# Four buffers for normed rows, another order of the first loads and of the row stores, and the attention weights split in the last expert

## The chip, the cores and the metric

The kernel runs on one core of a Trainium2 chip: TensorE (PE), VectorE (DVE), ScalarE (ACT), GpSimd (POOL) and SyncE (SP, which here only issues DMAs), and 16 DMA engines. The metric is device time in microseconds.

## What is computed

x has 4 batches of 1024 tokens by 256. Three steps follow each other, each with a residual: half a mixture of experts (8 experts, 2 choices for each token, 512 slots for each expert and choice), attention with 16 heads, and half the mixture again.

```python
x = x + 0.5 * _L0_ffn_ref(_layernorm(x), router_w, w1, w2, bias)
x = x + _L0_attn_ref(_layernorm(x), wq, bq, wk, bk, wv, bv, wo, bo)
x = x + 0.5 * _L0_ffn_ref(_layernorm(x), router_w, w1, w2, bias)
# _L0_ffn_ref: scores = softmax(xf @ router_w); top_k(scores, 2); for k in (0, 1):
#   xe = rows of the tokens whose choice k is the expert, at most 512, zeros behind them
#   h = gelu(xe @ w1); ye = h @ w2; out[token] += ye * weight of choice k
```

## The kernel before

Each engine has its own hand-written program; semaphores join them. The change touches the first step, which has two stages.

**Routing**, once for each batch b of 1024 tokens (8 tiles of 128). VectorE takes statistics (`stats_dve`, L266 and L270), GpSimd raises the variance to -1/2 (`norm_pool`, L284 and L286), VectorE writes normed rows into a buffer (`norm_dve`, L276 and L278). TensorE transposes them (L292), ScalarE and VectorE write the high and low part of the transposed rows (L298, L304), TensorE computes logits (L313, L315), VectorE picks two experts (`choice_dve`) and a slot in the row buffer for each choice (`slot_dve`, L370 to L403). Then GpSimd stores the rows by `route_pool` (L412): 16 indirect DMAs for a batch, 8 tiles for choice 0 and then 8 for choice 1, into `expert_rows` in DRAM. That buffer, of 8192 slots of 259 numbers, is first filled with zeros by 16 DMAs of 518 KB (L1289): slots of choice 0 lie in the first half, those of choice 1 in the second. Normed rows have two buffers, `XN` and `A`, used in turn: batch b + 2 is written when all stores of batch b have landed (semaphore `sent`). `A` holds the attention weights first, which ScalarE and VectorE split into `WH` and `WL` (L1365, L1405) ahead of all routing.

**Experts**. For each expert and choice (`block_pe`), TensorE runs 8 up products (L478) and, two behind, 8 down products (L491); it transposes the rows of the block that comes next (`xe_pe`, L452) after the fourth up product. SyncE loads rows into `XR` (`row_sync`, L429). For expert 0 it does so when the stores of choice k of all four batches have landed (`scattered0`, `scattered1`); then it stores x to `token_sum` (L693, four DMAs of 1 MB) and loads the weights of expert 1 (L424, L425) and its rows. ScalarE applies the gelu (L522) and, in the block of choice 1, splits the next expert's weights; ahead of that block's first gelu it waits for them (`w_in`). VectorE splits each hidden block (L563, L565) and, ahead of expert 0, the low parts of its weights (L584, L587) and adds the bias to x (`start_dve`, L678). GpSimd adds results to `token_sum` (L647), once the x stores have landed.

## Time and profile before

| | us |
|---|---|
| median of 3 runs (lowest, highest) | 1796.1 (1793.99, 1799.91) |
| the profiled execution | 1794.92 |
| its span | 1793.1 |
| TensorE busy | 1516.4, 85% of the span |
| VectorE, ScalarE, GpSimd busy | 1112.8, 786.2, 722.0 |

Busy time is a sum over stages that differ. The page cuts the span into 40 slices of 44.8 us and gives each engine's busy share in tenths; the first slices show the routing stage, from the fourth on the experts. A timeline row gives start, duration, engine, line, tiles, count and the idle time before it with what ended it. A DMA issue has a duration on its queue and a time to landing.

### The profile page before, as it was taken

To read this page: it belongs to the slowest core of one execution; us is meant where nothing else is said; L and a number is where in the kernel's file an instruction comes from. 1 tells how busy PE (TensorE), PEld (TensorE's weight loads), DVE (VectorE), ACT (ScalarE), POOL (GpSimd) and SP (SyncE) were. 2 spreads that over 40 slices of the span, in tenths; PEclk is the share of its full clock that TensorE was granted. 3 is DMA by queue.
4 is the path that set the end of the run, shared out by engine and by line. 5 is a ranking of instruction groups with operands and counts; after the bars stand their busy time and mean duration, and the time that the engine had idled before them with its cause. 6 is when DMAs were issued, how large, how long until landed. Compare 5 with 4: busy or idle time off the path is not lost. (4 is left out here: it accounts for less than half of the span.)

```text
span 1793.1 us, 31511 instructions
## 1 busy us (share of the span) xinstructions
PE 1516.4 (85%) x10048; PEld 1088.7 (61%) x10048; DVE 1112.8 (62%) x2539; ACT 786.2 (44%) x1690; POOL 722.0 (40%) x629
## 2 busy tenths in 40 slices
PE   2427999999983789999988998999963999999996
PEld 2416888888972334435544554444432888888895
DVE  4573555555534868778987799777634654455552
ACT  1112444444421155665655566656542344444441
POOL 1673555555525303401350336030133455555562
PEclk9958999999996689999989999999985999999998
DMA  9327333433214401221122312231112433333441
GB/s 328 135 89 220 90 94 94 94 72 86 48 22 143 123 27 32 90 73 38 46 64 63 105 35 70 74 109 48 33 47 94 118 94 94 91 88 91 94 92 64
DMA packets 129706, 157.35 MB, mean 88 GB/s; under 512 B 15419, under 2 KB 118405, under 8 KB 129488
## 3 DMA queue, kind: packets, MB, share of 16 engines
q1 hardware_dynamic: 105408, 122.33, 21.6%
q0 software_dynamic: 24192, 33.69, 9.8%
q8 instruction: 56, 0.92, 0.2%
q14 instruction: 50, 0.41, 0.1%
HBM read 92.45 MB, written 68.85 MB: 90 GB/s over the span
## 5 line engine op out<-in xcount | busy, mean ns | idle before, releaser
L990 ACT ACTIVATE PR<-bank 128x512 f32<-128x512 f32 (+3 forms) x768 | 350.6, 491 | 224.9 <-PE bank L980 166.6
L930 DVE TENSOR_REDUCE MX<-bank 128x1 f32<-128x512 f32 (+3 forms) x608 | 366.0, 654 | 85.0 <-PE bank L919 52.4
L647 POOL DMA_INDIRECT token_sum<-YS,GOAL x120 | 203.2, 1693 | 318.7 <-ACT YS L538 268.9
L563 DVE CAST HH<-GE 128x512 fp32r<-128x512 f32 x256 | 117.4, 459 | 330.7 <-ACT GE L522 327.7
L491 PE MATMUL bank<-W2H,HH 128*128 128x256 f32 x1024 | 291.5, 285 | 17.5 <-DVE HL L565 17.5
L522 ACT ACTIVATE GE<-bank 128x512 f32<-128x512 f32 x256 | 152.4, 600 | 336.4 <-PE bank L478 319.2
L491 PE MATMUL bank<-W2L,HH 128*128 128x256 f32 x1024 | 290.5, 284 | 0.0
L491 PE MATMUL bank<-W2H,HL 128*128 128x256 f32 x1024 | 289.6, 283 | 0.0
L977 PE MATMUL bank<-STQ,STK 99*128 99x512 bf16 (+3 forms) x768 | 250.6, 338 | 20.5 <-ACT PR L990 12.9
L915 PE MATMUL bank<-STK,STQ 96*128 96x512 bf16 (+3 forms) x768 | 238.6, 348 | 20.6 <-DVE MX L930 15.2
L491 PEld LDWEIGHTS bank<-W2H,HH 128*128 128x128 f32 x1024 | 193.9, 189 | 31.4 <-issue 18.3
L491 PEld LDWEIGHTS bank<-W2H,HL 128*128 128x128 f32 x1024 | 193.6, 189 | 7.5
L565 DVE TENSOR_TENSOR HL<-GE,HH 128x512 fp32r<-128x512 f32 x256 | 189.3, 740 | 8.8
L491 PEld LDWEIGHTS bank<-W2L,HH 128*128 128x128 f32 x1024 | 193.5, 189 | 0.0
L915 PEld LDWEIGHTS bank<-STK,STQ 96*128 96x128 bf16 x768 | 68.6, 100 | 176.2 <-DVE MX L930 104.1
L412 POOL DMA_INDIRECT expert_rows<-XN,SLT x96 | 96.6, 1006 | 196.0 <-DVE XN L403 154.5
L1005 PE MATMUL bank<-PR,V 128*32 128x512 f32 (+3 forms) x1536 | 170.4, 517 | 0.5 <-ACT PR L990 0.5
L478 PE MATMUL bank<-XEH,W1H 128*128 128x512 f32 x512 | 165.4, 404 | 3.4 <-DVE XEL L463 3.4
L478 PE MATMUL bank<-XEL,W1H 128*128 128x512 f32 x512 | 162.3, 398 | 0.0
L478 PE MATMUL bank<-XEH,W1L 128*128 128x512 f32 x512 | 161.0, 395 | 0.0
L977 PEld LDWEIGHTS bank<-STQ,STK 99*128 99x128 bf16 x768 | 76.2, 100 | 114.7 <-ACT PR L990 68.7
L587 POOL TENSOR_TENSOR W2L<-WRAW,W2H 128x256 fp32r<-128x256 f32 x112 | 105.6, 943 | 39.2 <-ACT W2H L511 39.2
(144 smaller groups left out, 2350.7 us busy)
## 6 DMA issues: line engine op xcount, KB each, us to landing
WRAW<-in_L_ffn_w_dram SPq DMA_DIRECT2D x32, 1024.0 KB, 8.8
XR<-expert_rows SPq DMA_DIRECT2D x32, 518.0 KB, 4.6
qk_parts<-PT SPq DMA_DIRECT2D x32, 384.0 KB, 2.6
STQ<-qk_parts SPq DMA_DIRECT2D x192, 64.0 KB, 2.1
STK<-qk_parts SPq DMA_DIRECT2D x192, 64.0 KB, 2.1
expert_rows<-ZERO SPq DMA_DIRECT2D x16, 518.0 KB, 9.2
token_sum<-X SPq DMA_DIRECT2D x8, 1024.0 KB, 6.0
X<-in_L_attn_x_dram SPq DMA_DIRECT2D x4, 1024.0 KB, 11.9
```

Source lines behind the costliest of these rows:

```text
L478: ins = nc.tensor.matmul(UP[f % 4][:, :], w[:, d, cols], a[k][:, d, :], start=(i == 0), stop=(i == len(ops) - 1))
L491: ins = nc.tensor.matmul(o, h[:, f % 4, rows], w[:, f, :], start=(f == 0 and t % 2 == 0 and i == 0), stop=(f == NF - 1 and i == 2), skip_g ...
L522: nc.scalar.activation(GE[:, f % 2, :], UP[f % 4][:, :], ACT.Gelu_apprx_tanh).then_inc(s["gelu"], 1)
L563: nc.vector.tensor_copy(HH[:, f % 4, :], GE[:, f % 2, :]).then_inc(s["h_hi"], 1)
L565: nc.vector.tensor_tensor(HL[:, f % 4, :], GE[:, f % 2, :], HH[:, f % 4, :].bitcast(F32), ALU.subtract).then_inc(s["h_lo"], 1)
L587: ops.tensor_tensor(W2L[:, f, :], WRAW2[:, f, :], W2H[:, f, :].bitcast(F32), ALU.subtract).then_inc(s["w2_lo"], 1)
L647: nc.gpsimd.indirect_dma_start(out=acc[ph][:, :], out_offset=bass.IndirectOffsetOnAxis(ap=GOAL[:, k, t:t + 1], axis=0), in_=YS[k][:, t, :] ...
L915: ins = nc.tensor.matmul(o[:, k, :], STQ[g % 2][0:STACK, h, q * P:q * P + P], STK[g % 2][0:STACK, h, c * C:c * C + cols], start=(k == 0), ...
L930: nc.vector.tensor_reduce(rows, o, AX.X, ALU.max).then_inc(at["mx_red"], 1)
L977: ins = nc.tensor.matmul(STB[n % 2][:, 0:cols], STK[g % 2][0:ROWS, h, j * P:j * P + P], STQ[g % 2][0:ROWS, h, q0:q0 + cols], start=True, s ...
L990: nc.scalar.activation(PR[:, n % (2 * GH), 0:cols], STB[n % 2][:, 0:cols], ACT.Exp, scale=SCORE_SCALE).then_inc(at["exp"], 1)
L1005: ins = nc.tensor.matmul(PVB[32 * h:32 * h + 32, off:C], V[:, j, (g * GH + h) * VW:(g * GH + h) * VW + 32], PR[:, (step * GH + h) % (2 * G ...
```

## The change

- Normed rows have four buffers (`XN`, `A`, `XN2`, `XN3`), slots too. `XN3` lies over `WH` and `WL`. The waits on `sent` in the first step are gone.
- SyncE's first DMA is x of batch 0; then 8 zero fills, x of batch 1, 8 fills, x of batches 2 and 3. Fills are counted by choice (`filled0`, `filled1`). Constants, router weights (into a buffer of their own, `RWF`) and biases are issued by ScalarE.
- VectorE runs statistics of batch b + 1 between the transposes and the choice of batch b, and norms batch b + 1 straight after the slots of batch b.
- GpSimd stores in the order (batch, choice): (0,0), (0,1), (1,0), (1,1), (2,0), (3,0), (2,1), (3,1), with the variance step of batch 2 after the first and of batch 3 after the second.
- The attention weights are loaded into `A` behind the rows of expert 0, and split in the last expert: ScalarE in the block of choice 0, VectorE in that of choice 1. TensorE waits for them ahead of attention.

The diff, cut to its core:

```diff
+        hctx = ExitStack()
+        XN3 = sb("XN3", [P, TPB, DR], F32, hctx)
+        hctx.close()
...
-        SLT2 = sb("SLT2", [P, TOPK * TPB], U32)
+        SLTS = [SLT] + [sb(f"SLT{n}", [P, TOPK * TPB], U32) for n in range(1, NB)]
+        RWF = sb("RWF", [P, DH, NE], F32)
...
-        XNS, SLTS = (XN, A), (SLT, SLT2)
+        XNS = [XN, A, sb("XN2", [P, TPB, DR], F32), XN3]
...
+        def route_pool(pool, s, b, xn=XN, slt=SLT, choices=range(TOPK)):
             gate(pool, s["route"], 1 + b)
-            for c in range(TOPK):
+            for c in choices:
...
                 sp.wait_ge(rt[ph][f"scattered{k}"], SCATTERED * NB)
                 row_sync(sp, s, 0, k)
+            if ph == 0:
+                for i, wt in enumerate((wq, wk, wv, wo)):
+                    sp.dma_start(A[:, 2 * i:2 * i + 2, 0:D], wt.rearrange("(c p) n -> p c n", p=P)).then_inc(su["dma"], 16)
...
+        def attention_hi(act, i):
+            act.wait_ge(su["dma"], 32 + 64)
+            nc.scalar.activation(WH[:, i, :, :], A[:, 2 * i:2 * i + 2, 0:D], ACT.Copy).then_inc(su["act"], 1)
+
+        def attention_low(dve, i):
+            dve.wait_ge(su["act"], 1 + i + 1)
+            nc.vector.tensor_tensor(WL[:, i, :, :], A[:, 2 * i:2 * i + 2, 0:D], WH[:, i, :, :].bitcast(F32),
+                                    ALU.subtract).then_inc(su["split"], 1)
...
-                block_act(act, s, NE - 1, k, True, ends=(ph == 1))
+                block_act(act, s, NE - 1, k, True, ends=(ph == 1),
+                          beside=(lambda f: attention_hi(act, f - 4) if 4 <= f < 8 else None) if ph == 0 and k == 0 else None)
...
-                block_dve(dve, s, NE - 1, k, True)
+                block_dve(dve, s, NE - 1, k, True,
+                          beside=(lambda f: attention_low(dve, f) if f < 4 else None) if ph == 0 and k == 1 else None)
...
+        FILLED, SPARE = 16 * NE, 16 * 7
...
-            for i, wt in enumerate((wq, wk, wv, wo)):
-                sp.dma_start(A[:, 2 * i:2 * i + 2, 0:D], wt.rearrange("(c p) n -> p c n", p=P)).then_inc(su["dma"], 16)
-            sp.dma_start(XN[:, 0, 0:DH * NE].rearrange("p (c n) -> p c n", c=DH), router_w.rearrange("(c p) n -> p c n", p=P)).then_inc(su["dma"], 16)
-            sp.dma_start(KC[:, :], consts).then_inc(su["dma"], 16)
-            for m, v in enumerate((bq, bk)):
-                sp.dma_start(BQK[:, m, :], v.rearrange("(c p) -> p c", p=P), allow_slow_non_contiguous=True).then_inc(su["dma"], 16)
-            for buf, v in ((BV, bv), (BO, bo), (FB, fbias.rearrange("a b d -> (a b d)"))):
-                sp.dma_start(buf[:, :], v.partition_broadcast(P)).then_inc(su["dma"], 16)
-            for b in range(NB):
+            def x_sync(b):
                 sp.dma_start(xb(b), batch_tiles[b]).then_inc(x_in[b], 16)
 
+            def fill_sync(c):
+                for i in range(c * NE, (c + 1) * NE):
+                    sp.dma_start(xe[i * CAP:(i + 1) * CAP, :].rearrange("(p r) d -> p (r d)", p=P), ZERO[:, :]).then_inc(su[f"filled{c}"], 16)
+
+            x_sync(0)
             sp.wait_ge(su["zeros"], 1)
-            for i in range(SLOTS // CAP):
-                sp.dma_start(xe[i * CAP:(i + 1) * CAP, :].rearrange("(p r) d -> p (r d)", p=P), ZERO[:, :]).then_inc(su["filled"], 16)
+            fill_sync(0)
+            x_sync(1)
+            fill_sync(1)
+            x_sync(2)
+            x_sync(3)
...
-            pe.wait_ge(su["split"], 6)
+            pe.wait_ge(su["split"], 4)
...
-                    turn_pe(l, XNS[b % 2], i, bank[i % 2])
+                    turn_pe(l, XNS[b], i, bank[i % 2])
...
+            pe.wait_ge(su["split"], 5 + 4)
...
-            act.wait_ge(su["dma"], SETUP_DMAS)
-            nc.scalar.activation(WH[:, :, :, :].rearrange("p m d n -> p (m d) n"), A[:, :, 0:D], ACT.Copy)
-            nc.scalar.activation(RW[:, :, 0:NE], XN[:, 0, 0:DH * NE].rearrange("p (c n) -> p c n", c=DH), ACT.Copy).then_inc(su["act"], 1)
+            act.dma_start(KC[:, :], consts).then_inc(su["dma"], 16)
+            act.dma_start(RWF[:, :, :], router_w.rearrange("(c p) n -> p c n", p=P)).then_inc(su["dma"], 16)
+            for m, v in enumerate((bq, bk)):
+                act.dma_start(BQK[:, m, :], v.rearrange("(c p) -> p c", p=P), allow_slow_non_contiguous=True).then_inc(su["spare"], 16)
+            for buf, v in ((BV, bv), (BO, bo), (FB, fbias.rearrange("a b d -> (a b d)"))):
+                act.dma_start(buf[:, :], v.partition_broadcast(P)).then_inc(su["spare"], 16)
+            act.wait_ge(su["dma"], 32)
+            nc.scalar.activation(RW[:, :, 0:NE], RWF[:, :, :], ACT.Copy).then_inc(su["act"], 1)
...
-            dve.wait_ge(su["dma"], SETUP_DMAS)
-            nc.vector.tensor_scalar(FB[:, :], FB[:, :], 0.5, None, ALU.mult)
...
-            nc.vector.tensor_tensor(WL[:, :, :, :].rearrange("p m d n -> p (m d) n"), A[:, :, 0:D],
-                                    WH[:, :, :, :].rearrange("p m d n -> p (m d) n").bitcast(F32), ALU.subtract).then_inc(su["split"], 1)
-            nc.vector.tensor_tensor(RW[:, :, NE:2 * NE], XN[:, 0, 0:DH * NE].rearrange("p (c n) -> p c n", c=DH),
-                                    RW[:, :, 0:NE].bitcast(F32), ALU.subtract).then_inc(su["split"], 2)
-            dve.wait_ge(su["split"], 6)
-            for b in range(2):
-                route_stats(b)
+            route_stats(0)
+            dve.wait_ge(su["act"], 1)
+            for dst, col in ((ID16, K_ID), (LT16, K_LT), (MASK16, K_MASK)):
+                nc.vector.tensor_copy(dst[:, :], KC[:, col:col + P]).then_inc(su["split"], 1)
+            nc.vector.tensor_tensor(RW[:, :, NE:2 * NE], RWF[:, :, :], RW[:, :, 0:NE].bitcast(F32), ALU.subtract).then_inc(su["split"], 1)
+            for b in range(NB):
                 norm_dve(dve, ln["r0"], b, XNS[b], True, b)
-            for b in range(NB):
-                if b >= 2:
-                    dve.wait_ge(rt[0]["sent"], b - 1)
-                    norm_dve(dve, ln["r0"], b, XNS[b % 2], True, b)
                 for i in range(4):
                     turn_dve(dve, ln["r0"], b, i, bank[i % 2])
-                if b + 2 < NB:
-                    route_stats(b + 2)
+                if b + 1 < NB:
+                    route_stats(b + 1)
                 choice_dve(dve, rt[0], b, bank[6])
-                slot_dve(dve, rt[0], b, bank[7], SLTS[b % 2], XNS[b % 2])
+                slot_dve(dve, rt[0], b, bank[7], SLTS[b], XNS[b])
+            dve.wait_ge(su["spare"], SPARE)
+            nc.vector.tensor_scalar(FB[:, :], FB[:, :], 0.5, None, ALU.mult).then_inc(su["split"], 1)
+            dve.wait_ge(su["split"], 5)
...
-            for b in range(3):
+            for b in range(2):
                 route_norm(b)
-            for b in range(NB):
-                pool.wait_ge(su["filled"], FILLED)
-                route_pool(pool, rt[0], b, XNS[b % 2], SLTS[b % 2])
-                if b == 0:
-                    route_norm(3)
-                if b + 2 < NB:
-                    for c in range(TOPK):
-                        pool.wait_ge(rt[0][f"scattered{c}"], SCATTERED * (b + 1))
-                    pool.sem_inc(rt[0]["sent"], 1)
+            for n, (b, c) in enumerate(((0, 0), (0, 1), (1, 0), (1, 1), (2, 0), (3, 0), (2, 1), (3, 1))):
+                pool.wait_ge(su[f"filled{c}"], FILLED)
+                route_pool(pool, rt[0], b, XNS[b], SLTS[b], (c,))
+                if n in (0, 1):
+                    route_norm(2 + n)
```

GpSimd in the routing stage, before: RSTD is the variance step of a batch, each `expert_rows` row the indirect stores of 128 normed rows each (the first of a group is shown, and once the 15 behind it).

```order
L412 DMA expert_rows<-XN,SLT 8192x259 [waits setup_filled,rt0_route]
L412 DMA expert_rows<-XN,SLT 8192x259 x15
L284 TENSOR_SCALAR VE<-MV 128x8 [waits ln_r0_rstd,ln_r0_stats]
L286 TENSOR_TENSOR RSTD<-VE,NEGHALF 128x8 [waits ln_r0_rstd_link]
L412 DMA expert_rows<-A,SLT2 8192x259 [waits rt0_scattered0,rt0_scattered1,setup_filled,rt0_route]
L412 DMA expert_rows<-XN,SLT 8192x259 [waits rt0_scattered0,rt0_scattered1,setup_filled,rt0_route]
L412 DMA expert_rows<-A,SLT2 8192x259 [waits setup_filled,rt0_route]
```

The same place of the changed kernel (of each group of 8 stores the first is shown; `XN2` and `XN3` are batches 2 and 3):

```order
L417 DMA expert_rows<-XN,SLT 8192x259 [waits setup_filled0,rt0_route]
L289 TENSOR_SCALAR VE<-MV 128x8 [waits ln_r0_rstd,ln_r0_stats]
L291 TENSOR_TENSOR RSTD<-VE,NEGHALF 128x8 [waits ln_r0_rstd_link]
L417 DMA expert_rows<-XN,SLT 8192x259 [waits setup_filled1,rt0_route]
L289 TENSOR_SCALAR VE<-MV 128x8 [waits ln_r0_rstd,ln_r0_stats]
L291 TENSOR_TENSOR RSTD<-VE,NEGHALF 128x8 [waits ln_r0_rstd_link]
L417 DMA expert_rows<-A,SLT1 8192x259 [waits setup_filled0,rt0_route]
L417 DMA expert_rows<-A,SLT1 8192x259 [waits setup_filled1,rt0_route]
L417 DMA expert_rows<-XN2,SLT2 8192x259 [waits setup_filled0,rt0_route]
L417 DMA expert_rows<-XN3,SLT3 8192x259 [waits setup_filled0,rt0_route]
L417 DMA expert_rows<-XN2,SLT2 8192x259 [waits setup_filled1,rt0_route]
L417 DMA expert_rows<-XN3,SLT3 8192x259 [waits setup_filled1,rt0_route]
```

The 16 stores of a batch are now two groups of 8, choice 0 of batches 2 and 3 stands ahead of their choice 1, no store waits for `scattered0` or `scattered1`, and the variance step of batch 3 has moved ahead of every store of batch 1.

SyncE at the start and at the first expert, before:

```order
L1285 DMA X<-in_L_attn_x_dram 128x8x256 x4
L1289 DMA expert_rows<-ZERO 128x1036 [waits setup_zeros]
L1289 DMA expert_rows<-ZERO 128x1036 x15
L1291 DMA token_sum<-ZERO 128x1024 x2
L424 DMA WRAW<-in_L_ffn_w_dram 128x2x1024
L425 DMA WRAW<-in_L_ffn_w_dram 128x8x256
L429 DMA XR<-expert_rows 128x4x259 [waits rt0_scattered0]
L429 DMA XR<-expert_rows 128x4x259 [waits rt0_scattered1]
L693 DMA token_sum<-X 128x8x256 [waits ffn0_biased] x4
L424 DMA WRAW<-in_L_ffn_w_dram 128x2x1024
L425 DMA WRAW<-in_L_ffn_w_dram 128x8x256
```

and of the changed kernel:

```order
L1296 DMA X<-in_L_attn_x_dram 128x8x256
L1300 DMA expert_rows<-ZERO 128x1036 [waits setup_zeros]
L1300 DMA expert_rows<-ZERO 128x1036 x7
L1296 DMA X<-in_L_attn_x_dram 128x8x256
L1300 DMA expert_rows<-ZERO 128x1036 x8
L1296 DMA X<-in_L_attn_x_dram 128x8x256 x2
L434 DMA XR<-expert_rows 128x4x259 [waits rt0_scattered0]
L434 DMA XR<-expert_rows 128x4x259 [waits rt0_scattered1]
L443 DMA A<-in_L_attn_wq_dram 128x2x256
L714 DMA token_sum<-X 128x8x256 [waits ffn0_biased] x4
L429 DMA WRAW<-in_L_ffn_w_dram 128x2x1024
```

Batch 1 of x now stands behind eight fills, and four loads into A (the first is shown) stand between the rows of expert 0 and the stores of x, with expert 1's weights still behind those.

VectorE in its first rows of work, before:

```order
L1399 TENSOR_SCALAR FB<-FB 128x256 [waits setup_dma]
L1404 CAST ID<-KC 128x128 [waits setup_act]
L1405 TENSOR_TENSOR WL<-A,WH 128x2048
L1407 TENSOR_TENSOR RW<-XN,RW 128x2x8
L266 BN_STATS BST<-X 128x6 [waits x_in0,setup_split]
L276 COPY XN<-KC 128x8 [waits ln_r0_rstd]
L266 BN_STATS BST<-X 128x6 [waits ln_r0_stats,x_in1]
L276 COPY A<-KC 128x8 [waits ln_r0_rstd]
L304 TENSOR_TENSOR XTL<-bank,XTH 128x2x256 [waits ln_r0_hi] x4
```

and of the changed kernel:

```order
L271 BN_STATS BST<-X 128x6 [waits x_in0]
L1435 CAST ID<-KC 128x128 [waits setup_act]
L1436 TENSOR_TENSOR RW<-RWF,RW 128x2x8
L281 COPY XN<-KC 128x8 [waits ln_r0_rstd]
L309 TENSOR_TENSOR XTL<-bank,XTH 128x2x256 [waits ln_r0_hi] x4
L271 BN_STATS BST<-X 128x6 [waits ln_r0_stats,x_in1]
L343 COPY LA<-bank 128x64 [waits rt0_logits]
```

The split of the attention weights has left the start, and the norm of batch 1 has left the place ahead of the first XTL; the statistics of batch 1 wait for `x_in1` between XTL and the choice of batch 0.

## Rows read from the trace of the kernel before

**Rows 1.** The page, part 2: busy tenths of TensorE in 40 slices of 44.8 us
```profile
PE   2427999999983789999988998999963999999996
```
**Rows 2.** Timeline, GpSimd: start us, us, engine, line, tiles, count [idle before, releaser]
```profile
55.20 1.22 POOL L412 DMA_INDIRECT expert_rows<-XN,SLT  x1 [10.68 <-issue]
56.73 0.99 POOL L412 DMA_INDIRECT expert_rows<-XN,SLT  x1 [0.30 <-issue]
...
75.63 0.28 POOL L284 TENSOR_SCALAR VE<-MV 128x8 f32<-128x8 f32 x1
...
78.21 1.16 POOL L412 DMA_INDIRECT expert_rows<-A,SLT  x1 [0.40 <-issue]
...
101.97 1.06 POOL L412 DMA_INDIRECT expert_rows<-XN,SLT  x1 [3.40 <-issue]
...
134.70 1.90 POOL L412 DMA_INDIRECT expert_rows<-A,SLT  x1 [0.30 <-issue]
...
145.86 0.97 POOL L412 DMA_INDIRECT expert_rows<-A,SLT  x1 [0.30 <-issue]
```
**Rows 3.** Timeline, TensorE, 142 to 176 us
```profile
142.72 1.94 PE L452 MATMUL bank<-KC,XR 128*128 128x128 f32 x8 [25.82 <-issue]
146.35 1.19 PE L478 MATMUL bank<-XEH,W1H 128*128 128x512 f32 x2 [1.69 <-DVE XEL L463]
...
156.73 1.03 PE L452 MATMUL bank<-KC,XR 128*128 128x128 f32 x8
...
175.98 0.28 PE L491 MATMUL bank<-W2H,HH 128*128 128x256 f32 x1
```
**Rows 4.** Timeline, VectorE, 17 to 136 us
```profile
17.68 2.71 DVE L266 BATCH_NORM_STATS2 BST<-X 128x6 f32<-128x256 f32 x8
...
23.51 0.17 DVE L276 COPY XN<-KC 128x8 f32<-128x8 f32 x1 [2.33 <-POOL RSTD L286]
...
46.02 0.23 DVE L338 COPY LA<-bank 128x64 f32<-128x64 f32 x1 [3.67 <-PE bank L315]
...
77.28 0.17 DVE L276 COPY XN<-KC 128x8 f32<-128x8 f32 x1 [3.62 <-POOLq L1491]
...
82.53 1.32 DVE L304 TENSOR_TENSOR XTL<-bank,XTH 128x512 fp32r<-128x512 f32 x2 [1.00 <-ACT XTH L298]
...
97.57 0.31 DVE L403 SCALAR_TENSOR_TENSOR XN<-EW,RS 128x8 f32<-128x8 f32 x2
...
126.87 8.88 DVE L678 TENSOR_TENSOR X<-X,FB 128x2048 f32<-128x2048 f32 x4
```
**Rows 5.** Timeline, SyncE: issue of expert 1's second weights
```profile
160.62 1.24 SPq L425 DMA_DIRECT2D WRAW<-in_L_ffn_w_dram  x1
```
**Rows 6.** Line 1285 alone, 15.9 to 16 us: the last load of x
```profile
L1285 SPq DMA_DIRECT2D X<-in_L_attn_x_dram x1: 2824/2824/2824, 13.1 to 13.1; - x1
...
DMA to landing us min/median/max: 11.6/11.6/11.6
```
**Rows 7.** Busy time by stretch; the last three numbers are clock, DMA share, GB/s
```profile
14.00:16.00 2.00, 0.00 (x0) 0.00 (x0) 1.13 (x4) 0.83 (x2) 0.00 (x0) 1.00 1.10 361
25.00:30.00 5.00, 1.41 (x7) 1.00 (x5) 4.63 (x20) 1.20 (x2) 0.00 (x0) 1.00 1.03 403
```
**Rows 8.** Line 429 alone, 138.5 to 150.2 us: the second load of rows
```profile
L429 SPq DMA_DIRECT2D XR<-expert_rows x1: 367/367/367, 149.9 to 149.9; - x1
...
DMA to landing us min/median/max: 4.1/4.1/4.1
```
**Rows 9.** Line 425 alone, 159 to 162 us: expert 1's second weights
```profile
DMA to landing us min/median/max: 12.1/12.1/12.1
```
**Rows 10.** Timeline, ScalarE, expert 0, first gelu of choice 1
```profile
173.51 0.62 ACT L522 ACTIVATE GE<-bank 128x512 f32<-128x512 f32 x1
```
**Rows 11.** Timelines in the last expert: ScalarE from 498 us, VectorE from 512 us
```profile
498.79 0.60 ACT L522 ACTIVATE GE<-bank 128x512 f32<-128x512 f32 x1 [2.23 <-PE bank L478]
...
512.17 0.43 DVE L563 CAST HH<-GE 128x512 fp32r<-128x512 f32 x1 [0.18 <-ACT GE L522]
```

21 lines of the change are left out of this document (8 added, 13 removed).

## The prediction, made before the changed kernel ran

> **What bounds the kernel now.** I read the busy tenths of the page first. TensorE stands at 9 in most slices from the fourth on; the slices at 2, 4 and 2 are the first ones [rows 1]. So time is to be had only ahead of the experts, and a shift of the first expert moves all that follows by the same amount, unless a load behind it is late. The timelines say what the start waits for. TensorE transposes the first rows at 142.72 and multiplies from 146.35; it wants the rows of choice 1 at 156.73 and, in the block of choice 1, begins its down products at 175.98 [rows 3]. Those rows wait for the stores: GpSimd issues the first at 55.20 and the last at 145.86, 0.97 long, so until 146.83 [rows 2]. The load of the second rows is issued at 149.85, 3.0 after that, and lands 4.1 later, at 153.95 [rows 8]. TensorE comes 2.8 us after them. So the start is a chain of three: time of the first store, length of the store chain, loads at the first expert.
>
> **The first store, 55.20 before.** In the kernel before, VectorE's statistics begin at 17.68, behind the split of the attention weights; norm begins at 23.51, logits are read at 46.02, and the first store is 9.2 later [rows 2, 4]. The change takes the split and seven loads out of the way and the norm of batch 1 out of the middle of batch 0. Two conditions now set the first store.
>
> First, x of batch 0. From statistics to norm it is 5.8; from norm to the end of the last XTL 6.6, as batch 2 has it without interruption (77.28 to 83.85); logits and the choice until the slots of batch 2 end take another 14.0 (to 97.88), and I allow 1.0 from there to the store: 27.4 after x of batch 0 has landed. A load of 518 KB alone lands in 4.1 [rows 8], and 530 KB more at 361 GB/s [rows 7] are 1.5, so with the issue at about 0.8 it lands no sooner than 6.4; behind three others a load of x took 11.6 [rows 6], which gives 12.4. I take 8, near the low end since only KC and router weights are ahead or beside: first store at 35.4.
>
> Second, x of batch 1: its statistics stand ahead of VectorE's choice of batch 0. Before, the last x landed at 13.1 + 11.6 = 24.7 [rows 6], after 5.87 MB; at 361 GB/s that is 16.3, so 8.4 are start, slow broadcast loads and landing. Before these were A 1.05, constants and biases 0.62, x 4.19. Now 6.96 MB come ahead of and with x of batch 1: 2.7 MB of loads at 361 GB/s are 7.5, 4.24 MB of fills at 403 GB/s [rows 7] are 10.5, with the same 8.4 it lands at 26.4. Statistics need 3.5 (the 5.8 less the 2.33 that VectorE waits for the variance, [rows 4]), then come the 9.2: first store at 39.1. The later one decides: **39.1**, 16.1 earlier. Bounds: 35.4 if batch 1's load is in time, 42 if the slow loads cost more where they now run beside x.
>
> **The store chain, 91.6 before** (55.20 to 146.83): 64 stores every 1.28 [rows 2] are 82.0; one variance step 2.6 (75.63 to 78.21); the wait for landed stores of batch 1 or 0 at 101.97, 3.4; and four stores at 1.90 in place of 0.97 beside VectorE's x + bias [rows 2, 4], 3.7. The change removes the 3.4 and has two variance steps in the chain. The second is queued behind 16 stores only (issued by 23.1 after the first store) but needs the statistics of batch 3, which VectorE takes after the transposes of batch 2. Batch 1's slots are done 20.6 after batch 0's (77.28 to 97.88, [rows 4]), its successor's statistics another 6.6 + 3.5 later, so at 29.7 after the first store. GpSimd waits some 6.6 us there, with 48 stores queued behind it. Variance done, the next store is at 32.4; 48 stores are 61.6; the x + bias still comes beside the stores of (3,0), 3.7. End at 97.6 after the first store: **6.0 longer** than before, at 136.7 against 146.83. The chain of slots keeps up: batch 3's are due at 61.8 + 1.0, GpSimd comes to (3,0) at 63.3. If logits run at the slow rate in every batch, a batch takes 22 and the end moves by up to 3.
>
> **The first expert.** Stores of choice 0 are complete with (3,0), at 77.1 after the first store, 116.2; the first up product follows as before 9.75 after it, at about 126, 20 earlier. This buys little: the fifth up product needs choice 1's rows after 10.4, at 136.4, and these now come 16 stores later, at 136.7 + 3.0 + 4.1 = 143.8. TensorE waits 7 us there. Against 156.73 this is 12.9 earlier, of which the slow clock after the wait (eight transposes in 1.94 at 142.72, 1.03 at 156.73, [rows 3]) may take up to 2.
>
> Behind those rows stand four loads into A, 1.05 MB, which SyncE did not have there, then 4 MB of x stores and the weights of expert 1. Before, these weights landed at 160.62 + 12.1 = 172.7 [rows 5, 9], 22.9 after the issue of the second rows, and ScalarE's first gelu of choice 1, which waits for them, came at 173.51 [rows 10]: a slack of 0.8. Now they land 22.9 + 2.8 after the issue (the 1.05 MB at 361 to 403 GB/s are 2.6 to 2.9; nothing is the other bound, if the loads slip into the gap before x is moved): 139.7 + 25.7 = 165.4. TensorE would be ready for that gelu at 143.8 + 16.8 = 160.6, 162.6 with the slow clock. So the weights decide: gelu at 165.5, the down product 1.9 behind it, 167.4 against 175.98 [rows 3]: **8.6 us gained**.
>
> **The rest at nothing.** ScalarE's four pieces of `WH` (0.5 each) fall into waits of 2.23; VectorE's four pieces of `WL`, some 0.6 each, stand where it waits 0.18 per block [rows 11], but the down products that need its results follow 2.8 apart and it works 1.1 of them, so 1.8 per block stays inside. Without that cover it would be 4 x 0.6 = 2.4. Bias and spare loads are long landed.
>
> **A rule that bears on it.** Four stores took 1.90 beside x + bias [rows 2, 4], with two inputs in SBUF. The Trainium skill, SBUF — State Buffer, section on who interferes with whom, says that `tensor_tensor` has no two-port mode and infers that descriptor generation isn't held up by it; by that rule the 3.7 would be no port wait. The trace has them beside it on exactly those four; I keep them. By the rule, were they absent now, the time would be 3.7 lower.
>
> The Trainium skill, DMA: Bandwidth & Descriptors, section on queues, rings and completion order, has each DMA engine take turns between the queues with work. By it the biases on ScalarE's queue slow x of batch 0, not only what is behind them; even with x of batch 0 at 11.6 the first store is at 39.0, as in my sum.
>
> **Rivals.** (1) *Loads are kinder*: batch 1's x in time (first store 35.4, 3.7 less) or the A loads for nothing (2.8 less). Each is open since the trace shows neither mix; gain 11 to 12.5, 1783.5 to 1785. For it: the gap at 150 in which A could go. Against: from 151 to 173 the queue is full. (2) *Batches at the slow rate, or slow stores beside full DMA queues*: the first ten stores now run while fills still move, where before the queues were quiet; the wait at batch 3's statistics takes 6.6 of that. With 22 per batch, and first store at 42, gain 1 to 5, about 1793. (3) *Slower than before*: x of batch 1 lands behind all fills' traffic and not in its turn. Each microsecond after 26.4 moves everything; at 35.0 the gain is gone, at 40.4 the kernel is 0.3% slower. If it lands with the last fills, at some 44 (twice 4.24 MB at 403 is 21, plus 23), the time is 1796.1 + 9 = 1805. Against: before, x and fills landed in order. (4) The change does not do what it says: reordering choices alone gives nothing, since the second rows come last; that is in the sum.
>
> **The numbers.** Profile 1794.9 - 8.6 = 1786.3; the median of the runs shown is 1.2 above the profile, so 1787.5. Forecast 0.50 (1785.5 to 1790.5), rival 1 0.24, rival 2 0.20, rival 3 0.06. Range 1781.5 to 1794. A measurement tells 0.3%, 5.4 us: faster by more 0.75 (forecast, rival 1, little of 2), within 0.20, slower 0.05.
>
> **What would show it.** First store at 39 and statistics of batch 1 waiting for x right ahead of it; a wait of 6 to 7 on GpSimd before the second variance step; last store near 136; TensorE idle 6 to 7 ahead of the second transposes; first gelu of choice 1 held until the weights land near 165. Wrong would be: a first store after 43, stores over 1.3 apart outside x + bias, or idle time between expert 7 and attention.

## The result, and the profile after

The changed kernel takes 1784.13 us (median of 8 runs, 1781.06 to 1791.9), the kernel before 1796.68 beside it: ratio 0.9931, 95% interval 0.9913 to 0.9949, so 12.5 us less. In a second comparison, below, the ratio was 0.9952 (0.9933 to 0.9971). The forecast was 8.6 us less, in the range 1781.5 to 1794. The profiled execution has a span of 1781.7 against 1793.1. All lines of the code are 5 to 21 further down: stores are L417, transposes of rows L460, up products L486, down products L499, gelu L539, x + bias L699.

The page's part 2 of the changed kernel, answering to [rows 1]:
```profile
PE   3538999999974789999988998999963999999996
```
The first three slices hold 3, 5, 3 in place of 2, 4, 2, and the fourth 8 in place of 7. The work is the same; it begins earlier.

VectorE's timeline, answering to [rows 4] (start, duration, ..., idle time before it and its end):
```profile
7.16 2.71 DVE L271 BATCH_NORM_STATS2 BST<-X 128x6 f32<-128x256 f32 x8 [4.01 <-DMA X<-in_L_attn_x_dram]
...
13.49 0.18 DVE L281 COPY XN<-KC 128x8 f32<-128x8 f32 x1 [2.36 <-POOL RSTD L291]
...
24.03 2.71 DVE L271 BATCH_NORM_STATS2 BST<-X 128x6 f32<-128x256 f32 x8 [3.76 <-DMA X<-in_L_attn_x_dram]
...
93.89 0.22 DVE L343 COPY LA<-bank 128x64 f32<-128x64 f32 x1 [7.08 <-PE bank L320]
```
x of batch 0 is there at 7.16; VectorE then waits for x of batch 1, from 20.27 to 24.03, ahead of its choice for batch 0.

GpSimd's timeline, answering to [rows 2]:
```profile
36.98 1.57 POOL L417 DMA_INDIRECT expert_rows<-XN,SLT  x1 [6.90 <-issue]
...
68.18 0.24 POOL L289 TENSOR_SCALAR VE<-MV 128x8 f32<-128x8 f32 x1 [8.41 <-issue]
...
103.27 0.97 POOL L417 DMA_INDIRECT expert_rows<-XN,SLT  x1 [2.40 <-issue]
...
108.56 2.57 POOL L417 DMA_INDIRECT expert_rows<-XN,SLT  x1 [0.30 <-issue]
111.44 1.90 POOL L417 DMA_INDIRECT expert_rows<-XN,SLT  x1 [0.30 <-issue]
...
137.29 0.97 POOL L417 DMA_INDIRECT expert_rows<-XN,SLT  x1 [0.30 <-issue]
```
The first store comes 18.2 us earlier than before, the last ends 8.6 earlier (138.26 against 146.83). Between them the chain has grown: 8.41 at the variance step of batch 3, 2.40 ahead of the stores of (3,0), and four slow stores.

TensorE's timeline, answering to [rows 3], and ScalarE's, answering to [rows 10]:
```profile
123.61 1.94 PE L460 MATMUL bank<-KC,XR 128*128 128x128 f32 x8 [25.73 <-issue]
...
143.52 1.96 PE L460 MATMUL bank<-KC,XR 128*128 128x128 f32 x8 [5.59 <-DMA XR<-expert_rows]
...
167.03 0.39 PE L499 MATMUL bank<-W2H,HH 128*128 128x256 f32 x1 [1.71 <-DVE HL L584]
...
165.19 0.60 ACT L539 ACTIVATE GE<-bank 128x512 f32<-128x512 f32 x1 [2.37 <-DMA WRAW<-in_L_ffn_w_dram]
...
194.91 0.60 ACT L539 ACTIVATE GE<-bank 128x512 f32<-128x512 f32 x1 [2.54 <-PE bank L486]
```
The first transposes come 19.1 earlier than before; TensorE then waits 5.59 for the second rows, and the gelu 2.37 for expert 1's weights. The down product of [rows 3] stands at 167.03, 8.95 earlier than before.

**A marker.** The last of these rows is a gelu of the second expert, at which the experts run evenly. In the kernel before the same gelu is this one (ScalarE's timeline):
```profile
203.81 0.60 ACT L522 ACTIVATE GE<-bank 128x512 f32<-128x512 f32 x1 [2.57 <-PE bank L478]
```
I call it the marker. It moved by 8.90 us, the span by 11.4. From the marker to the last gelu of expert 7 it is 323.2 us in both traces. From there to the first gelu of the second mixture, so over the attention, it is 864.1 before and 862.2 after; what follows takes 401.9 and 401.4. So 2.5 us of the gain in the trace arise far from the change; whether they belong to it is the first question for the runs.

### The profile page after: what moved, and what is told of

It reads as the page before. It is cut to its first block and busy times, and to the rows that moved or that the text cites. A ratio compares the mean times of both kernels' runs of the same rounds, so it can differ in the third digit from the quotient of the medians.

```text
span 1781.7 us, 31517 instructions
## 1 busy us (share of the span) xinstructions
PE 1519.5 (85%) x10048; PEld 1091.1 (61%) x10048; DVE 1106.1 (62%) x2542; ACT 785.9 (44%) x1693; POOL 719.8 (40%) x629
## 5 line engine op out<-in xcount | busy, mean ns | idle before, releaser
L499 PE MATMUL bank<-W2H,HH 128*128 128x256 f32 x1024 | 291.9, 285 | 19.7 <-DVE HL L584 19.7
L539 ACT ACTIVATE GE<-bank 128x512 f32<-128x512 f32 x256 | 152.0, 599 | 337.8 <-PE bank L486 316.0
L499 PE MATMUL bank<-W2L,HH 128*128 128x256 f32 x1024 | 290.5, 284 | 0.0
L499 PE MATMUL bank<-W2H,HL 128*128 128x256 f32 x1024 | 289.4, 283 | 0.0
L499 PEld LDWEIGHTS bank<-W2H,HH 128*128 128x128 f32 x1024 | 193.9, 189 | 34.1 <-issue 18.8
L499 PEld LDWEIGHTS bank<-W2H,HL 128*128 128x128 f32 x1024 | 193.8, 189 | 7.5
L417 POOL DMA_INDIRECT expert_rows<-XN,SLT x112 | 117.0, 1045 | 195.7 <-DVE XN L408 154.2
L499 PEld LDWEIGHTS bank<-W2L,HH 128*128 128x128 f32 x1024 | 193.5, 189 | 0.0
L486 PE MATMUL bank<-XEH,W1H 128*128 128x512 f32 x512 | 165.8, 405 | 3.4 <-DVE XEL L471 3.4
L486 PE MATMUL bank<-XEL,W1H 128*128 128x512 f32 x512 | 162.3, 398 | 0.0
L486 PE MATMUL bank<-XEH,W1L 128*128 128x512 f32 x512 | 161.1, 396 | 0.0
```

The source lines that it names most:

```text
L417: nc.gpsimd.indirect_dma_start(out=xe[:, :], out_offset=bass.IndirectOffsetOnAxis(ap=slt[:, c * TPB + t:c * TPB + t + 1], axis=0), in_=xn[ ...
L486: ins = nc.tensor.matmul(UP[f % 4][:, :], w[:, d, cols], a[k][:, d, :], start=(i == 0), stop=(i == len(ops) - 1))
L499: ins = nc.tensor.matmul(o, h[:, f % 4, rows], w[:, f, :], start=(f == 0 and t % 2 == 0 and i == 0), stop=(f == NF - 1 and i == 2), skip_g ...
L539: nc.scalar.activation(GE[:, f % 2, :], UP[f % 4][:, :], ACT.Gelu_apprx_tanh).then_inc(s["gelu"], 1)
```

## The experiments

Each run is read twice: by the place of its marker, which shows what an edit does to the start, and by its time. "After" stands for the changed kernel. The table gives all runs; the last column is the span less the marker.

| | first store | last store ends | marker | rest of the span |
|---|---|---|---|---|
| before | 55.20 | 146.83 | 203.81 | 1589.3 |
| after | 36.98 | 138.26 | 194.91 | 1586.8 |
| after_again | 36.65 | 137.91 | 196.18 | 1586.7 |
| two_buffers | 37.96 | 155.86 | 214.10 | 1590.7 |
| split_first | 43.47 | 144.62 | 198.95 | 1594.2 |
| batch_order | 37.23 | 135.91 | 192.77 | 1582.1 |
| norm_only | 36.68 | 134.23 | 192.48 | 1586.6 |
| chain | 37.05 | 128.31 | 184.96 | 1588.9 |
| chain_timed | 36.87 | 127.70 | 185.96 | 1582.8 |
| pieces | 36.67 | 134.56 | 192.92 | 1590.1 |
| a_late | 37.60 | 138.80 | 194.09 | 1595.1 |
| loads | 37.33 | 138.75 | 193.69 | 1591.5 |
| best | 36.50 | 123.49 | 183.60 | 1586.7 |
| x_first | 35.51 | 133.07 | 191.21 | 1579.5 |

The rest varies by 15.6 us with no pattern by edit. So one execution can't tell an edit worth a few microseconds by its time; the marker can do it better, but not to the tenth. The changed kernel was traced twice and has it at 194.91 and 196.18, chain and chain_timed are one kernel too and have it at 184.96 and 185.96. So a difference of up to 1.3 us between two markers can't be told from chance, and each gain below that rests on one trace is uncertain by as much. Two_buffers, split_first, batch_order, chain_timed, best, after and after_again were timed over 6 to 12 executions; the others have one.

### Do the buffers matter? two_buffers

```diff
-        XNS = [XN, A, sb("XN2", [P, TPB, DR], F32), XN3]
+        XNS = [XN, A, XN, A]
             for b in range(NB):
+                if b >= 2:
+                    for c in range(TOPK):
+                        dve.wait_ge(rt[0][f"scattered{c}"], SCATTERED * (b - 1))
                 norm_dve(dve, ln["r0"], b, XNS[b], True, b)
```


> The changed kernel with two buffers of normed rows in place of four: batch 2 and batch 3 are normed into the buffers of batch 0 and 1, so VectorE waits before each norm until the stores of that batch have landed. Theory (the buffers are what frees the store chain): norm of batch 2 starts at about 61 instead of 58, norm of batch 3 at about 94 instead of 80, slots of batch 3 at 116 to 119 instead of 102.4; GpSimd waits some 13 us more in front of the stores of (3,0), the last store ends at 151 to 154 instead of 138.3 and the kernel takes 11 to 15 us more than the changed one, so about what the kernel before takes (1796). Rival (the gain comes from the early first store alone and the buffers only move waits): GpSimd's wait at (3,0) grows by under 5 us and the time stays within 3 us of the changed kernel's 1784.

Time 1806.53 us, ratio to the kernel before 1.0058 (1.0036 to 1.0079). GpSimd's timeline, then VectorE's:
```profile
72.94 0.24 POOL L289 TENSOR_SCALAR VE<-MV 128x8 f32<-128x8 f32 x1 [12.19 <-issue]
...
120.76 0.97 POOL L417 DMA_INDIRECT expert_rows<-A,SLT  x1 [15.13 <-issue]
...
62.56 0.17 DVE L281 COPY XN<-KC 128x8 f32<-128x8 f32 x1 [3.71 <-issue]
...
97.58 0.37 DVE L281 COPY A<-KC 128x8 f32<-128x8 f32 x1 [12.90 <-issue]
```
VectorE waits 3.71 and 12.90 for landed stores, and GpSimd's waits grow from 8.41 and 2.40 to 12.19 and 15.13; with a first store 1.0 later, the last ends 17.6 later and the marker comes 19.2 later. The theory holds, and I had it too small (11 to 15; the time says 22, the marker 19). The new order needs a third buffer: without it, a first store 17 us earlier than before ends in a kernel that is slower than before.

### What is moving the split worth? split_first

```diff
-        XNS = [XN, A, sb("XN2", [P, TPB, DR], F32), XN3]
+        XNS = [XN, A, sb("XN2", [P, TPB, DR], F32), XN]
...
+            for i, wt in enumerate((wq, wk, wv, wo)):
+                sp.dma_start(A[:, 2 * i:2 * i + 2, 0:D], wt.rearrange("(c p) n -> p c n", p=P)).then_inc(su["dma"], 16)
             x_sync(0)
...
+            nc.scalar.activation(WH[:, :, :, :].rearrange("p m d n -> p (m d) n"), A[:, :, 0:D], ACT.Copy)
...
+            nc.vector.tensor_tensor(WL[:, :, :, :].rearrange("p m d n -> p (m d) n"), A[:, :, 0:D],
+                                    WH[:, :, :, :].rearrange("p m d n -> p (m d) n").bitcast(F32), ALU.subtract)
...
+                if b == 3:
+                    dve.wait_ge(su["act"], 2)
...
+                if n == 1:
+                    for k in range(TOPK):
+                        pool.wait_ge(rt[0][f"scattered{k}"], SCATTERED)
+                    pool.sem_inc(su["act"], 1)
```
This version leaves out the loads and the split of the changed kernel. The last lines are new waits: GpSimd waits behind (0,1) until the stores of batch 0 have landed, and lets VectorE norm batch 3.


> The changed kernel with the attention weights loaded first and split at the start again (on ScalarE and VectorE, ahead of the statistics of batch 0), no loads of them at the first expert and no split beside the last expert; since their buffers are then taken, batch 3 is normed into the buffer of batch 0, whose stores have long landed. The order of stores and the other loads stay. Theory (the end is set by first store, store chain and the loads at the first expert, in sum): first store 3 to 6 us later than 36.98, last store later by the same; but the weights of expert 1 stand behind 1.05 MB less, which gives back about 2.8, so the first gelu of choice 1 comes only 0.5 to 3 us later than 165.19 and the kernel takes 1784.5 to 1787. Rival (taking the split out of the start is worth what it moves the first store by): 3 to 6 us more than the changed kernel, 1787 to 1790.

Time 1789.71 us, ratio 0.9981 (0.9959 to 1.0003). Its first store comes 6.5 later than after's (3 to 6 expected), the gelu at 169.16 and the marker 4.0 later, and the time lies in the rival's 1787 to 1790: the rival holds. Its GpSimd timeline shows something else too:
```profile
74.65 0.24 POOL L286 TENSOR_SCALAR VE<-MV 128x8 f32<-128x8 f32 x1 [8.40 <-DVE MV L272]
...
109.70 0.97 POOL L414 DMA_INDIRECT expert_rows<-XN,SLT  x1 [2.40 <-issue]
```
Batch 3 went into batch 0's buffer here, and both waits are those of after (8.41, 2.40). With this order of stores three buffers do what four do; the fourth brings nothing. GpSimd's own wait for the stores of batch 0 lies inside the 8.40; whether three suffice where the variance step comes later, as in chain, wasn't run. By the markers, the order of the first loads, the buffers and the store order without the moved split gain 4.9 us (203.81 to 198.95), and the moved split 4.0 (198.95 to 194.91), since 2.5 of its 6.5 go back at expert 1's weights. What the order of the first loads is worth by itself wasn't run.

### What is the order by choice worth? batch_order

```diff
-            for n, (b, c) in enumerate(((0, 0), (0, 1), (1, 0), (1, 1), (2, 0), (3, 0), (2, 1), (3, 1))):
+            for n, (b, c) in enumerate(((0, 0), (0, 1), (1, 0), (1, 1), (2, 0), (2, 1), (3, 0), (3, 1))):
```


> The changed kernel with its stores in the order of batches, (2,1) ahead of (3,0). Theory (the chain ends with the rows of choice 1, so rows of choice 0 ready early buy nothing): TensorE's first transposes come 7 to 8 us later, at about 131, its wait of 5.59 for the second rows is gone, the last store ends about 2.4 us earlier (the wait of 2.40 ahead of (3,0) has other work in front of it), and the first gelu of choice 1 comes at 162.5 to 165; time equal to the changed kernel's or up to 2.5 us less. Rival (early rows of choice 0 are what the change lives on): the first gelu of choice 1 comes as much later as the first transposes, and the time is 5 to 8 us more.

TensorE's timeline:
```profile
131.88 1.94 PE L460 MATMUL bank<-KC,XR 128*128 128x128 f32 x8 [33.75 <-issue]
135.51 1.19 PE L486 MATMUL bank<-XEH,W1H 128*128 128x512 f32 x2 [1.69 <-DVE XEL L471]
```
No wait for the second rows follows. First transposes 8.3 later, last store 2.35 earlier, gelu at 163.02, marker 2.14 earlier. Time 1784.13, ratio 0.9952 (0.9930 to 0.9973), not to be told from after's. So the order by choice brings nothing by itself, and by the store chain it costs the 2.40 ahead of (3,0); the time can't show so little.

### The wait at the variance step: norm_only and chain

norm_only moves the step of batch 3 behind (1,0); chain does that in the order of batches as well.
```diff
-                if n in (0, 1):
-                    route_norm(2 + n)
+                if n in (0, 2):
+                    route_norm(2 + n // 2)
```


> The changed kernel with the variance step of batch 3 moved behind (1,0) alone; the stores keep the order by choice. Theory (in the order by choice the stores of (3,0) stand ahead of (2,1) and must wait for the slots of batch 3, at 103.3): the 8 us go from in front of the step to in front of (3,0), which starts at 103.3 as in the changed kernel, and last store and time are the same within 1 us (138.3, the gelu at 194.9). So order by choice costs the whole 8 to 10 us that the order of batches gains. Rival (moving the step is what gains, whatever the order): last store at 128 to 131 and the gelu at 185 to 188.

> The changed kernel with two rows of its list altered: the stores in the order of batches, and GpSimd's variance step of batch 3 behind (1,0) instead of behind (0,1). In the changed kernel this step waits 8.41 us for the statistics of batch 3 with 48 stores queued behind it, while the slots of batch 1 are ready (57.9). Theory (that wait is the largest thing left in the chain): (1,0) starts at about 60 instead of 70.4, the wait shrinks to under 1, (3,0) starts at 103.3 as before since the slots of batch 3 are the limit there, the last store ends at 127 to 129 instead of 138.3; TensorE's first transposes stay at 123 to 125 and its wait of 5.59 for the second rows is gone; the gelu in the second expert that stands at 194.91 in the changed kernel comes at 185 to 187, and the time is 8 to 10 us less. Rival (stores issued earlier wait for something else, the slots or the DMA queues): wait of 8 moves in front of the stores of batch 2 or 3, last store at 135 or later, that gelu not before 192.

GpSimd's timeline of norm_only:
```profile
99.28 0.97 POOL L417 DMA_INDIRECT expert_rows<-XN,SLT  x1 [7.06 <-issue]
```
The wait did go to (3,0), as the theory says, but (3,0) starts at 99.28, not 103.3, so the marker gained 2.4. That is another thing: VectorE's waits for the logits of batches 1 and 2 were 2.07 and 1.99 long, where after has 3.67 twice. Part of the logits matmuls ran at the quicker pace (a pair in 0.39 and not 0.60), and the move can't have done that to batch 1, whose logits were read at 47.72, ahead of it. That is 3.3 of the 4.0 by which the slots of batch 3 end earlier (98.41 instead of 102.39); 0.3 are an earlier first store, and 0.4 lie elsewhere in VectorE's batches. From the start of (3,0) to the end of the last store it is 34.95, in after 34.99. So the move alone gains about nothing, as the theory says, and the 4.0 are slots that came early, nearly all by chance. What differs between the two paces is told in the last section.

Chain has no wait over 0.5 us behind its first store; its rows beside x + bias, and the first transposes:
```profile
104.75 2.90 POOL L417 DMA_INDIRECT expert_rows<-XN,SLT  x1 [0.30 <-issue]
107.96 1.90 POOL L417 DMA_INDIRECT expert_rows<-XN,SLT  x1 [0.30 <-issue]
...
127.34 0.97 POOL L417 DMA_INDIRECT expert_rows<-XN,SLT  x1 [0.30 <-issue]
...
124.22 1.94 PE L460 MATMUL bank<-KC,XR 128*128 128x128 f32 x8 [29.99 <-issue]
```
Last store 9.95 earlier, marker 9.95 earlier, no wait for second rows, 0.45 of the gelu for weights. Two batches had quick logits here too, but that doesn't count: 48 stores, at 1.28, and two variance steps end at 103.4, and at the slow pace of after the slots of batch 3 end at 102.4 and their first store comes at 103.3. Neither edit does this by itself: batch_order gained 2.1 and norm_only about nothing. In the order by choice the wait moves to (3,0), and in the order of batches it stays at the variance step.

### Slow stores beside x + bias: pieces

```diff
-                nc.vector.tensor_tensor(xb(b), xb(b), FB[:, :].unsqueeze(1).to_broadcast([P, TPB, D]),
-                                        ALU.add).then_inc(ff[0]["biased"], 1)
+                for t in range(TPB):
+                    ins = nc.vector.tensor_tensor(xb(b, t), xb(b, t), FB[:, :], ALU.add)
+                ins.then_inc(ff[0]["biased"], 1)
```


> The changed kernel with VectorE's x + bias in 32 instructions of 128x256 instead of 4 of 128x2048. Stores beside the four large ones took 2.57 and three times 1.90, elsewhere 0.97. Theory (a store's descriptors wait for the end of the VectorE instruction that runs, once per instruction): with short instructions each store beside them takes 1.0 to 1.3, the last store ends 3 to 4 us earlier, at 134 to 135.5, and the gelu at 194.91 comes 3 to 4 us earlier. Rival (the two share the way into SBUF by bytes, whatever the size of an instruction): stores beside x + bias still add 3.5 to 4.5 us in sum, last store at 138 to 139.

VectorE's and GpSimd's timelines:
```profile
107.66 10.80 DVE L700 TENSOR_TENSOR X<-X,FB 128x256 f32<-128x256 f32 x32
...
108.22 1.04 POOL L417 DMA_INDIRECT expert_rows<-XN,SLT  x1 [0.30 <-issue]
109.56 1.04 POOL L417 DMA_INDIRECT expert_rows<-XN,SLT  x1 [0.30 <-issue]
```
The same bytes in 32 instructions take VectorE 10.8 instead of 8.9, and the stores beside them 1.04 instead of 1.90. The last store ends 3.7 earlier, of which 0.3 is an earlier first store. The rival, by bytes, falls. The trace of after says when a held store goes on. Line 699 alone, 100 to 120 us:
```profile
L699 DVE TENSOR_TENSOR X<-X,FB x4: 2278/2278/2280, 108.0 to 114.6; 128x2048 f32<-128x2048 f32 x4
```
These four instructions end at 110.29, 112.49, 114.69 and 116.89, and the four slow stores end at 111.13, 113.34, 115.54 and 117.74, each 0.84 or 0.85 behind one. So a store that meets a running instruction waits for its end, once. The marker gained 2.0, not 3 to 4, since the gelu waited 2.67 for weights where after's waited 2.37, and what follows took 1.9 longer (last section); against after_again, whose gelu waited 3.12, it is 3.3.

### Loads in front of the gelu: a_late and loads

a_late puts the four loads of attention weights behind the loop over experts; loads turns that loop besides:
```diff
+            if ph == 0:
+                next_weights(0)
             for k in range(TOPK):
                 sp.wait_ge(rt[ph][f"scattered{k}"], SCATTERED * NB)
                 row_sync(sp, s, 0, k)
...
+            with sp.Fori(0, NE - 2) as e:
+                next_rows(e)
+                next_weights(e + 1)
+            next_rows(NE - 2)
```


> The changed kernel with the four loads of the attention weights issued behind the loop over experts, right ahead of the last expert, instead of at the first. Theory (these 1.05 MB are ahead of the weights of expert 1 and hold the first gelu of choice 1): the weights of expert 1 land at about 162.4 instead of 165.2, the gelu no longer waits for them and comes where TensorE's second rows let it, at 163 to 164.5; expert 7 and attention 0.7 to 2.2 us earlier. Rival (the loads slip into a gap of the queues, and the gelu is set by something else): gelu within 0.3 of 165.19.

> The changed kernel with the weights of the next expert issued ahead of an expert's rows instead of behind them (so those of expert 1 come before the first rows), and the attention weights loaded behind the loop over experts. Theory (the gelu of choice 1 was held 2.37 us by the weights of expert 1, and the rows hold it otherwise): no wait for weights at that gelu, the one at 194.91 comes at 192.7 to 193.3, as the late loads of the attention weights alone have it (0.8 earlier with a first store 0.6 later). Rival (4.2 MB of weights issued ahead delay the first and second rows, or a buffer of weights isn't free): rows of choice 0 or 1 later by over 1 us and the gelu at 195 or later.

In both, the gelu no longer waits for weights (it comes at 163.83 and 163.45). Counted from the first store, the marker comes at 156.5 and 156.4, where after has 157.9 and its repetition 159.5: a gain of 1.4 to 3.2, of which the lower end is hardly more than markers scatter. TensorE gets the second rows 107.0 and 107.2 behind the first store (after and its repetition 106.5), so 0.5 to 0.7 later. a_late's marker, 194.09, lies in what its theory allows; that of loads, 193.69, is 0.4 later than its 193.3, with a first store 0.35 later. The weights of one expert are 2.1 MB, not the 4.2 of its rival. Issuing them ahead of the rows as well brought nothing over the late attention weights alone.

### Is x of batch 1 what holds the first store? x_first

```diff
-            x_sync(0)
+            for b in range(NB):
+                x_sync(b)
             sp.wait_ge(su["zeros"], 1)
             fill_sync(0)
-            x_sync(1)
             fill_sync(1)
-            x_sync(2)
-            x_sync(3)
```


> The changed kernel with all four loads of x issued ahead of the 16 fills. In the changed kernel VectorE waits 3.76 us for x of batch 1 and takes its statistics at 24.03, so that the logits of batch 0 are read at 27.81. Theory (logits of batch 0 are ready by themselves at about the same time: last XTL at 20.27, 16 pairs of logits matmuls at the slow pace of 0.43 each after it): x of batch 1 is there before 20, statistics at 20.3, VectorE then waits for TensorE, logits are read at 27.2 to 27.7 and the first store comes 0.1 to 0.7 earlier (36.3 to 36.9), as long as the fills are in time for it. Rival 1 (x of batch 1 is what holds the first store): 3.8 earlier, 33.2. Rival 2 (fills, now behind 4.2 MB of x, are last): first store at 38 or later, waiting for the fills of choice 0.

VectorE's and GpSimd's timelines:
```profile
6.12 2.71 DVE L271 BATCH_NORM_STATS2 BST<-X 128x6 f32<-128x256 f32 x8 [2.96 <-DMA X<-in_L_attn_x_dram]
...
26.31 0.22 DVE L343 COPY LA<-bank 128x64 f32<-128x64 f32 x1 [3.31 <-PE bank L320]
...
35.51 1.57 POOL L417 DMA_INDIRECT expert_rows<-XN,SLT  x1 [10.34 <-issue]
```
VectorE now waits for TensorE's logits. The first store is 1.47 earlier, more than the theory's 0.1 to 0.7, but x of batch 0 landed 1.04 earlier, which it didn't count; 0.4 remain for x of batch 1. So the theory holds in that part, and rival 1 (3.8) falls. In after, the two conditions are nearly tied. The time of this one execution, 1772.56 us, is no gain of 11: the marker gained 3.7, again with quick logits in two batches, and the rest of the span is the shortest of all, 1579.5.

### after again, and versions that beat both

> The changed kernel once more, beside the next ones. The time of its first row of work differs from the kernel before by 8.95 us in the trace, the span by 11.4, of which 1.9 appear at one place in the attention where the clock of the kernel before fell and that of the changed one didn't. Theory (the work itself differs by some 9 us, the rest is from one execution to the next): ratio to the kernel before 0.994 to 0.996, and this trace may show the slower stretch in the attention too. Rival (the other 2.4 us belong to the change): ratio 0.993 or lower again, and attention again over 10 us earlier than in the kernel before.

> The changed kernel with stores in the order of batches and GpSimd's variance step of batch 3 behind (1,0), timed. In one look the gelu that stands at 194.91 in the changed kernel came at 184.96, with the last store at 127.3. Theory (all of that reaches the end): 9 to 10.5 us less than the changed kernel in this comparison, ratio to the kernel before 0.988 to 0.9905. Rival (part of it is given back later, or the look was a lucky one for the router's clock, whose batches took 2 us less than before in it): ratio 0.991 or more, or that gelu at 187 or later.

> The two rows of the list as in the kernel beside it (stores by batch, variance step of batch 3 behind (1,0)), x + bias in 32 pieces of 128x256, weights of the next expert ahead of an expert's rows, and the attention weights loaded behind the loop. Theory (savings in the store chain add up: 9.95 from the list, 3.9 from the pieces; the order of the loads adds nothing here, since no gelu waits for weights once the second rows are in time): last store at 123.5 to 124.5, first transposes at 120 to 121, the gelu of 194.91 at 180.5 to 182, 13 to 14.5 us less than the changed kernel, ratio to the kernel before 0.985 to 0.9885. Rival (with the slow stores gone the slots of batch 3 or the loads set the end): gelu at 183.5 or later, gain over the kernel with the list alone under 1.5 us.

| | median us | ratio to the kernel before | interval |
|---|---|---|---|
| after_again | 1784.97 | 0.9952 | 0.9933 to 0.9971 |
| chain_timed | 1770.18 | 0.9889 | 0.9862 to 0.9915 |
| best | 1771.51 | 0.9895 | 0.9863 to 0.9927 |

After_again: ratio where the theory has it, but the attention took 861.3 us again, as in the first trace of after (862.2; before 864.1). Over all 14 profiled executions it took 854.1 to 869.1, with the same work in it; 2.8 us lie well inside. So nothing shows that the rest belongs to the change.

Chain_timed is 1.1% faster than the kernel before and by the two ratios 11 us faster than after (the medians lie 14.8 apart, the markers 9.0 and 10.2). Its ratio is the one that the theory gave, so the gain at the start reaches the end: two places in a list.

Best: the last store ended 4.2 us earlier than chain_timed's, at 123.49 as forecast, but the marker came only 2.4 earlier (1.4 against chain), at 183.60 and not 180.5 to 182, and the times can't be told apart. That is the rival. Where the store gain went is in SyncE's timeline, first of best, then of pieces, which has the same stores without the early weights:
```profile
107.56 0.37 SPq L429 DMA_DIRECT2D WRAW<-in_L_ffn_w_dram  x1
...
117.52 7.78 SPq L434 DMA_DIRECT2D XR<-expert_rows  x2
```
```profile
114.64 21.73 SPq L434 DMA_DIRECT2D XR<-expert_rows  x2
```
In best the eight stores of (3,0) end at 113.0 on GpSimd, and SyncE sees them landed 4.5 later; in pieces they end at 113.3 and are seen 1.4 later. Busy time by stretch says why, again best and then pieces (us, GpSimd busy, granted clock; the last two numbers are DMA share and GB/s):
```profile
112.00:114.00 2.00, 1.70 (x2) 0.50 0.99 311
114.00:116.00 2.00, 1.39 (x2) 0.50 1.06 390
```
```profile
112.00:114.00 2.00, 1.46 (x2) 1.00 0.22 80
```
2 MB of weights, issued at 107.56, still move when these stores are issued, and the stores land some 3 us later than in pieces. In the run "loads" they had passed before (3,0) was stored to its end. The list with the pieces, and the weights where they were, wasn't run; an estimate from these rows is that its first transposes would be 3 us ahead of best's.

## Why the prediction was right, step by step

**First store, 39.1 forecast, 36.98 measured.** The condition named as the later one was the right one, barely: by 0.4, where I had 3.7. x of batch 1 was there at 24.03, 2.4 before the 26.4 worked out; from its statistics to the store it took 12.95 where 3.5 + 9.2 = 12.7 stood. The other condition was 2 us too short: from x of batch 0 to the first store I had 27.4, and x_first, where it alone decides, took 29.4 (6.12 to 35.51). With 7.16 that gives 36.6, so nearly a tie. Of the 2 us, 0.5 lie between statistics and norm (6.3 for 5.8). The other 1.5 are the logits: I took the way from norm to slots from batch 2 of the kernel before, whose 32 logits matmuls took 5.5 (83.91 to 89.44), and here they took 7.0 (19.28 to 26.27 in x_first). Batch 2 had the quick pace for a while, and I took it for the rule.

**Store chain, 97.6 forecast, 101.3 measured.** The wait at the statistics of batch 3 was foreseen as 6.6 and is 8.41: the next store comes 33.4 after the first instead of 32.4. (3,0) was to start at 63.3 and starts at 66.3, another 2.0 later, with a wait of 2.40 where I had batch 3's slots in time; the batches took 22.0, which was the upper end of the text, not 20.6. The term of 20.6 is that same batch 2; with slow logits it is 22.1, and most of the 8.41 for 6.6 comes from it as well. The four slow stores cost 4.4 instead of 3.7. These sum to 3.7, the whole miss. The two misses, -2.1 and +3.7, left the last store at 138.26 instead of 136.7, 1.6 late.

**Loads at the first expert.** A third miss took the 1.6 back. SyncE's second load of rows (line 434 alone, 138.5 to 150.2 us):
```profile
L434 SPq DMA_DIRECT2D XR<-expert_rows x1: 368/368/368, 139.7 to 139.7; - x1
...
DMA to landing us min/median/max: 3.7/3.7/3.7
```
It was issued 1.4 behind the last store and landed 3.7 later, where I had 3.0 and 4.1 from the kernel before. So the rows landed at 143.4, and not at 143.8, after misses of -2.1, +3.7 and -2.0. The path and its waits were right; that the number is right to 0.4 is luck. What follows was worked out from the issue of this load, forecast for 139.7. Second rows 143.8 forecast, 143.52 measured; TensorE waits 5.59 for them, not 7, since its up product of choice 0 came at 127.25 and not 126. Gelu held until 165.5 forecast, 165.19 measured, by the weights of expert 1, as said. Down product 167.4 forecast, 167.03 measured. The term of the sum, 8.6, is 8.95. a_late and loads show that this wait is real and small.

**The rest at nothing.** Shown: from the marker to the end of expert 7 it is 323.2 us with the splits in the last expert and without them (split_first: 323.1). Ahead of attention TensorE is idle 27.2 behind the last down product, before 27.3.

**From the sum to the time.** 1787.5 was forecast and 1784.1 measured in one comparison, 0.9952 times the kernel before in the other, about 1788. The two intervals overlap, and the attention scatters by more than they differ; I had not put that scatter into the range, so that the first time lies in it is owed to its width.

**Rule and rows.** The slow stores were kept in the sum against an inference of the Trainium skill, SBUF — State Buffer, section on who interferes with whom, that descriptor generation isn't held up by `tensor_tensor`. Here the issue of a store was held up: 1.90 beside x + bias, 1.04 beside the same in short pieces, 0.97 alone. The same section does say that `tensor_tensor` with both inputs in SBUF contends with what GpSimd reads there; which access of the store is held up, no run here shows. Of VectorE instructions in a two-port mode it says that whoever issues first has the shared ports for the whole instruction; the four stores, each ending 0.85 behind an instruction, and the pieces behave like that.

**Rivals.** The first (x in time, or attention weights for nothing) didn't come: first store at 36.98, not 35.4, and the weights were held; of x in time it was only 0.4 short. The second came by half: batches at 22, and that cost the 3 us named, while the first store wasn't late and stores stayed 1.28 apart beside full queues. The third had no sign. The fourth was in the sum and right, with a price of its own, some 2 us (batch_order).

What I missed is what was left on the table. I wrote down the wait of 6.6 with 48 stores behind it and didn't ask why it should stay there; moving it and giving up the order by choice is worth about as much again as the whole change: by the markers of two traces each, 9.0 to 11.2 us against 7.6 to 8.9.

## What to carry to other kernels

When a queue is served in order, look at what is queued behind each wait: a short step that isn't ready costs all that stands behind it, and another place in the list costs nothing. Then ask which wait in the list is the next: the move alone gained nothing here (norm_only), the new order of stores alone 2.1, both together 10. Of two inputs that are both needed, the later one decides, so an order that brings the first early only moves a wait, unless it brings the second early too. Where one phase of a kernel varies by more than the edit is worth, measure the edit at a marker behind the phase that it touches, and count from the event that varies ahead of it.
